# A bound on the row numbers of 1662 gathers in a two-layer graph kernel, with rows beyond it passed over

## The chip, the cores and the metric

One Trainium2 chip, of which the kernel uses one core. The metric is the device time of one execution in microseconds (us); where several runs were made, their median. Engines are named as in the profile: PE (TensorE), DVE (VectorE), ACT (ScalarE), POOL (GpSimd), SP (SyncE, which here only issues DMAs).

## What is computed

A graph of 6250 nodes with 256 features each and 106250 edges (each edge has a source node `src` and a target node `dst`, sorted by `dst`). Two message-passing layers follow one another, each inside a residual and a layer norm:

```
x = layernorm(x + L0(x));   x = layernorm(x + L1(x))

L0:  agg[n] = mean of h[src] over the edges with dst == n
     out    = concat(h, agg) @ W.T + b
L1:  xp     = x @ W                                  # 8 heads of 32
     alpha  = leaky_relu(a_src[src] + a_dst[dst] + edge_attr @ ...)
     attn   = softmax of alpha over the edges of one dst
     out[n] = sum of xp[src] * attn over the edges with dst == n
     L1     = layernorm(x + out + bias) * gamma + beta
```

Every edge therefore needs one row of 256 floats of `x` in the first layer and one row of 264 floats of `xp` (256 and 8 logits) in the second, picked by the number in `src`. All those numbers lie between 0 and 6249, and the padding behind the last edge is 0.

## The kernel before

The edges are cut into 831 tiles of 128 (`USED`), one edge per partition. There are two phases, one per layer, with a barrier of all engines between them (L201). A third part of the program (`General`) runs only when the edges are not sorted closely enough; with these inputs it is branched over.

**Phase 0** (layer 0, from the start to about 1071 us). POOL issues one indirect DMA per tile (L256): it reads 128 row numbers from a column of `srcT` and fetches 128 rows of `x` into a slot of `ring`, which holds 8 slots of 4 tiles. Every fourth gather first waits on `summed` (`tiles_summed` in the profile's program), that PE is done with the slot's old rows. PE sums a tile with a matmul against a 0/1 matrix that DVE builds (`build_hot`, L561): two to four matmuls of 128x257 per tile (L451), accumulated in PSUM over the tiles of a block of 128 nodes. PE waits on `gathered[r]` once per four tiles. When a block closes, a chain of small steps on DVE, ACT and PE makes layer 0's output and the tables for layer 1 and SP stores them.

**Phase 1** (layer 1, from about 1072 us to the end). POOL again issues one indirect DMA per tile (L757), now from `xp_dram` into `rows`, which holds 60 tiles (`HELD`); every fifth gather waits that the tile 56 before it is summed. The tiles are handled in groups of 15 (`SPAN_TILES`): one group ahead of its sums a "front" of steps looks up the target logits, adds the source logits that came with the rows (L931, which waits on `gathered`), scans for the maxima (L935 to L956) and makes the weights; DVE multiplies the rows by them (`weigh`, L905), and PE sums them (L851).

On POOL's queue nothing but the gathers stands in either phase. Their order is the plain loop over the tiles. In the issuing code of both phases the only thing beside the gather is the wait:

```
for t in range(USED):
    b, r = t // BATCH, t // BATCH % SLOTS0
    if t % BATCH == 0:
        wait(pool, summed, BATCH * (b - SLOTS0 + 1))
    nc.gpsimd.indirect_dma_start(...).then_inc(gathered[r], 16)
```

Of the kernel before, what the change touches and what calls it, by code (L numbers as in the profile page):

```python
# [6 lines left out]
N, D, E, EDIM = 6250, 256, 106250, 64  # L7
# [57 lines left out]
def wait(engine, semaphore, value):  # L65

    if isinstance(value, int) and value <= 0:
        return
    engine.wait_ge(semaphore, value)
# [29 lines left out]
def gnn_kernel(nc, x, src, dst, edge_attr, w0, b0, w1, w_e, att_src, att_dst, att_edge, bias, gamma, beta, out):  # L99
    ctx = ExitStack()  # L100
    with ctx:
# [38 lines left out]
        def carve(*shape):  # L140
# [8 lines left out]
            if len(shape) == 3:  # L149
# [46 lines left out]
        turn_order = sorted([(CLOSES[c] + lag, c, kind) for c in range(BLOCKS)  # L196
                             for kind, lag in ((XT, TURN_X), (AGGT, TURN_AGG), (X1T, TURN_X1))])
        turn_no = {(kind, c): n for n, (_, c, kind) in enumerate(turn_order)}
        ends_at = {CLOSES[c]: c for c in range(BLOCKS)}

        with ExitStack() as phase:  # L201
# [27 lines left out]
            @block.gpsimd  # L229
            def _(pool):  # L230

                nc.gpsimd.iota(tile_no, [[P, CHUNKS]], base=0, channel_multiplier=1,
                               allow_small_or_imprecise_dtypes=True).then_inc(numbered, 1)
                nc.gpsimd.memset(ints[:, 0, 6, :], 0)
                nc.gpsimd.memset(ints[:, 1, 6, :], N)
                nc.gpsimd.memset(ints[:, 2, 6, :], N)
                nc.gpsimd.memset(ints[0:1, 2, 0, 0:1], -1).then_inc(blank, 1)
                nc.gpsimd.memset(ident[:, :], 0.0).then_inc(made, 1)
                pool.wait_ge(made, 1)
                nc.gpsimd.affine_select(out=ident[:, :], in_=ident[:, :], compare_op=ALU.not_equal, fill=1.0,  # L240
                                        base=0, pattern=[[-1, P]], channel_multiplier=1).then_inc(made, 1)
                nc.gpsimd.iota(iota[:, :], [[1, P]], base=0, channel_multiplier=0,
                               allow_small_or_imprecise_dtypes=True)
                nc.gpsimd.memset(ones[:, :], 1.0)
                nc.gpsimd.memset(v_edge[:, :], 0.0)
                nc.gpsimd.memset(ring[:, :, :, D:XROW], 1.0).then_inc(made, 1)

                for t in range(USED):
                    b, r = t // BATCH, t // BATCH % SLOTS0
                    if t == 0:  # L250
                        pool.wait_ge(prep_copied, 1)
                    if t == 4 * P:
                        pool.wait_ge(prep_copied, 2)
                    if t % BATCH == 0:
                        wait(pool, summed, BATCH * (b - SLOTS0 + 1))
                    nc.gpsimd.indirect_dma_start(  # L256
                        out=ring[:, r, t % BATCH, 0:D], out_offset=None, in_=x[:, :],
                        in_offset=bass.IndirectOffsetOnAxis(ap=srcT[:, t:t + 1], axis=0),
                    ).then_inc(gathered[r], 16)

            @block.sync
# [465 lines left out]
        with ExitStack() as phase:  # L727
# [23 lines left out]
            @block.gpsimd  # L751
            def _(pool):
                for t in range(USED):
                    b, r = t // STEP, t // STEP % SLOTS1
                    if t % STEP == 0:
                        wait(pool, summed, STEP * (b - SLOTS1 + 1))
                    nc.gpsimd.indirect_dma_start(  # L757
                        out=rows[:, t % HELD, :], out_offset=None, in_=xp_dram[:, :],
                        in_offset=bass.IndirectOffsetOnAxis(ap=srcT[:, t:t + 1], axis=0),
                    ).then_inc(gathered[r], 16)  # L760

            FETCHES = 16 * (GROUP + 1)
# [683 lines left out]
```

## Time and profile before

| | |
|---|---|
| median of 3 runs | 2174.34 us (2171.8 to 2175.24) |
| the profiled execution's own time | 2175.57 us |
| its span, first to last instruction | 2172.8 us |
| phase 0: first and last gather start | 11.9 and 1052.8 us |
| phase 1: first and last gather start | 1072.2 and 2111.7 us |
| PE busy | 1840.2 us (85%) |
| POOL busy | 1578.5 us (73%) |
| DVE busy | 943.3 us (43%) |
| granted TensorE clock, mean | 0.90 |

The profile is of one execution, 1.2 us above the median. Its span leaves out 2.8 us of that execution. "Busy" of PE is modelled and says little about how close PE is to its peak; "busy" of POOL for a gather is the time in which its descriptors are made, not the time in which the rows travel. For each group of instructions the page gives the idle time of the engine just ahead of them, and what ended most of it; "issue" there means that nothing the profile shows was waited for.

### The profile page before, as it was taken

To read this page: it belongs to the slowest core of one execution; us is meant where nothing else is said; L and a number is where in the kernel's file an instruction comes from. 1 tells how busy PE (TensorE), PEld (TensorE's weight loads), DVE (VectorE), ACT (ScalarE), POOL (GpSimd) and SP (SyncE) were. 2 spreads that over 40 slices of the span, in tenths; PEclk is the share of its full clock that TensorE was granted. 3 is DMA by queue.
4 is the path that set the end of the run, shared out by engine and by line. 5 is a ranking of instruction groups with operands and counts; after the bars stand their busy time and mean duration, and the time that the engine had idled before them with its cause. 6 is when DMAs were issued, how large, how long until landed. Compare 5 with 4: busy or idle time off the path is not lost.

```text
span 2172.8 us, 27467 instructions
## 1 busy us (share of the span) xinstructions
PE 1840.2 (85%) x8742; PEld 1511.9 (70%) x8742; DVE 943.3 (43%) x2462; ACT 479.0 (22%) x929; POOL 1578.5 (73%) x1677
## 2 busy tenths in 40 slices
PE   5998999999999999999657878887878878788885
PEld 4877777877877777778445767666666766666764
DVE  5221212121221212111236666766666766757765
ACT  1221212121211211121202222222222222222221
POOL 6777777777777777777577777777777777777760
PEclk9999999999999999999768888988878988888977
DMA  7555655565555555555345445555545545555540
GB/s 192 164 155 153 158 160 159 150 161 155 159 150 162 161 151 159 160 149 158 97 131 142 133 134 141 143 135 142 135 132 141 143 135 141 141 137 135 144 125 22
DMA packets 299640, 312.03 MB, mean 144 GB/s; under 512 B 190489, under 2 KB 246055, under 8 KB 299496
## 3 DMA queue, kind: packets, MB, share of 16 engines
q0 software_dynamic: 79776, 221.35, 37.0%
q1 hardware_dynamic: 218150, 87.19, 15.3%
q10 hardware_dynamic: 1570, 1.71, 0.3%
q8 instruction: 73, 1.20, 0.2%
q14 instruction: 71, 0.58, 0.1%
HBM read 282.60 MB, written 27.45 MB: 143 GB/s over the span
## 4 chain that ended last, share of the span: by engine, by line
PE 28%; DVE 14%; issue 3%; POOL 3%; ACT 2%; DMA 0%; DVEq 0%; POOLq 0%
PE bank L851 23%; DVE arena L905 3%; POOL arena L757 3%; PE bank L819 2%; PE bank L812 1%; DVE arena L893 1%; DVE bank L991 1%; DVE arena L997 1%; DVE arena L995 1%; ACT L865 1%; DVE arena L1019 1%; DVE arena L1017 1%; DVE bank L1014 1%; ACT bank L873 1%; DVE arena L919 1%
## 5 line engine op out<-in xcount | busy, mean ns | idle before, releaser
L757 POOL DMA_INDIRECT arena<-xp_dram,srcT x831 | 787.6, 948 | 271.4 <-issue 239.8
L256 POOL DMA_INDIRECT arena<-in_x,srcT x831 | 789.0, 949 | 261.8 <-issue 233.0
L851 PE MATMUL bank<-arena 128*128 128x264 f32 x2622 | 733.1, 432 | 40.5 <-DVE arena L905 40.5
L451 PE MATMUL bank<-arena 128*128 128x257 f32 x2622 | 671.3, 395 | 48.6 <-DMA arena<-in_x,srcT 46.9
L851 PEld LDWEIGHTS bank<-arena 128*128 128x128 f32 x2622 | 537.5, 215 | 143.1 <-issue 48.5
L451 PEld LDWEIGHTS bank<-arena 128*128 128x128 f32 x2622 | 487.2, 196 | 126.0 <-DMA arena<-in_x,srcT 62.8
L561 DVE TENSOR_TENSOR arena<-bank,relS 128x300 f32<-128x300 f32 x208 | 97.1, 468 | 516.8 <-PE bank L451 515.3
L905 DVE TENSOR_TENSOR arena<-arena,bank 128x1280 f32<-128x1280 f32 x167 | 244.7, 1465 | 0.0
L387 PEld LDWEIGHTS bank<-v_edge,arena 128*128 128x128 f32 x832 | 115.4, 201 | 8.6 <-issue 2.5
L387 PE MATMUL bank<-v_edge,arena 128*128 128x16 f32 x832 | 105.6, 260 | 2.1 <-DVEq L617 2.1
L893 DVE TENSOR_TENSOR arena<-bank,relS 128x375 f32<-128x375 f32 x167 | 89.9, 539 | 17.7 <-PE bank L851 17.1
L496 ACT COPY arena<-bank 128x512 f32<-128x512 f32 x104 | 60.6, 583 | 136.9 <-PE bank L375 136.9
L488 ACT COPY arena<-bank 128x256 f32<-128x256 f32 x147 | 54.8, 373 | 162.2 <-PE bank L395 161.8
L812 PE MATMUL bank<-ident,arena 128*128 128x128 f32 x224 | 42.0, 319 | 51.1 <-DVE arena L919 51.1
L819 PEld LDWEIGHTS bank<-arena 128*128 128x128 f32 x448 | 65.7, 215 | 25.8 <-ACT arena L861 15.3
L395 PE MATMUL bank<-ident,arena 128*128 128x128 f32 x294 | 62.9, 297 | 23.7 <-ACT arena L518 23.6
L672 DVE BATCH_NORM_STATS2 arena<-bank 128x6 f32<-128x256 f32 x49 | 21.2, 432 | 137.4 <-PE bank L427 137.4
L861 ACT COPY arena<-bank 128x512 f32<-128x512 f32 x56 | 32.5, 581 | 202.3 <-PE bank L812 195.6
L812 PEld LDWEIGHTS bank<-ident,arena 128*128 128x128 f32 x224 | 31.4, 163 | 65.1 <-DVE arena L919 60.2
L395 PEld LDWEIGHTS bank<-ident,arena 128*128 128x128 f32 x294 | 35.1, 148 | 59.3 <-ACT arena L518 37.4
L819 PE MATMUL bank<-arena 128*128 128x32 f32 x448 | 63.0, 288 | 14.5 <-ACT arena L861 8.6
L865 ACT ACT_TABLE_LOAD x55 | 70.6, 1283 | 1.0
(147 smaller groups left out, 1501.1 us busy)
## 6 DMA issues: line engine op xcount, KB each, us to landing
arena<-in_edge_attr SPq DMA_DIRECT2D x51, 512.0 KB
arena<-adst_dram SPq DMA_DIRECT2D x896, 1.0 KB
arena<-in_x,srcT POOLq DMA_INDIRECT x831, 2.8
arena<-xp_dram,srcT POOLq DMA_INDIRECT x831, 2.8
arena<-seg_dram SPq DMA_DIRECT2D x56, 192.0 KB
xp_dram<-arena SPq DMA_DIRECT2D x49, 132.0 KB
x_bias_dram<-arena SPq DMA_DIRECT2D x49, 128.0 KB, 2.3
x_beta_dram<-arena SPq DMA_DIRECT2D x49, 128.0 KB, 2.8
```

Of the source, the lines that this page charges most:

```text
L256: nc.gpsimd.indirect_dma_start(out=ring[:, r, t % BATCH, 0:D], out_offset=None, in_=x[:, :], in_offset=bass.IndirectOffsetOnAxis(ap=srcT[: ...
L387: last = nc.tensor.matmul(AE[:, 16 * q:16 * (q + 1)], edgeT[:, half, P * j:P * (j + 1)], v_edge[:, :], start=True, stop=True)
L395: last = nc.tensor.transpose(TURN[:, P * k:P * (k + 1)], source[:, P * k:P * (k + 1)], ident[:, :])
L451: last = nc.tensor.matmul(SUM[c % 2][:, 0:D + 1], strips[:, t % STRIPS, at:at + P], ring[:, r, t % BATCH, 0:D + 1], start=(t == OPENS[c]), ...
L561: nc.vector.tensor_tensor(strips[:, part, LEAD_IN:LEAD_IN + REACH], CONST[:, 0:REACH].unsqueeze(1).to_broadcast([P, BATCH, REACH]), relS[: ...
L757: nc.gpsimd.indirect_dma_start(out=rows[:, t % HELD, :], out_offset=None, in_=xp_dram[:, :], in_offset=bass.IndirectOffsetOnAxis(ap=srcT[: ...
L812: last = nc.tensor.transpose(TR[:, P * g:P * (g + 1)], hot[:, QUAD * g:QUAD * (g + 1), :].rearrange("p t w -> p (t w)"), ident[:, :])
L819: last = nc.tensor.matmul(LOOK[:, QUAD * HEADS * g:QUAD * HEADS * (g + 1)], hotT[:, P * g:P * (g + 1)], windows[:, p, g, :], start=True, s ...
L851: last = nc.tensor.matmul(SUM[c % 2][:, 0:XROW], strips1[:, t % SPAN_TILES, at:at + P], rows[:, t % HELD, :], start=(t == OPENS[c]), stop= ...
L865: nc.scalar.activation(powers, below, ACT.Exp).then_inc(powers_ready, 1)
L893: nc.vector.tensor_tensor(strips1[:, at:at + n, LEAD_IN:LEAD_IN + REACH], CONST[:, 0:REACH].unsqueeze(1).to_broadcast([P, n, REACH]), relS ...
L905: nc.vector.tensor_tensor(v, v, w.unsqueeze(3).to_broadcast([P, n, HEADS, C]), ALU.mult).then_inc(weighted, 1)
```

## The change

Both gathers get a bound for the row number, 6249 (`N - 1`), and the flag that a number beyond it is no error: such a row is passed over. Nothing else is touched. Since no number lies beyond 6249, the same rows are fetched as before.

```
@@ phase 0, L256
                     nc.gpsimd.indirect_dma_start(
                         out=ring[:, r, t % BATCH, 0:D], out_offset=None, in_=x[:, :],
                         in_offset=bass.IndirectOffsetOnAxis(ap=srcT[:, t:t + 1], axis=0),
+                        bounds_check=N - 1, oob_is_err=False,
                     ).then_inc(gathered[r], 16)
@@ phase 1, L757
                     nc.gpsimd.indirect_dma_start(
                         out=rows[:, t % HELD, :], out_offset=None, in_=xp_dram[:, :],
                         in_offset=bass.IndirectOffsetOnAxis(ap=srcT[:, t:t + 1], axis=0),
+                        bounds_check=N - 1, oob_is_err=False,
                     ).then_inc(gathered[r], 16)
```

In the built program the order of the instructions on every engine is what it was. Two things differ on POOL. Ahead of each of the 1662 gathers stands a register move that puts 6249 into a register of POOL's sequencer, and the gather names that register and no longer carries the mark that reports an error. And where a gather waited on a semaphore, the wait now stands on the register move ahead of it. The gathers of the branched-over general part are left as they were. In the changed file the gather of phase 1 stands at L758, all behind the first one moved by a line.

## Rows read from the trace of the kernel before

**Rows 1.** The page, part 5: groups of POOL and PE.

```profile
L757 POOL DMA_INDIRECT arena<-xp_dram,srcT x831 | 787.6, 948 | 271.4 <-issue 239.8
L256 POOL DMA_INDIRECT arena<-in_x,srcT x831 | 789.0, 949 | 261.8 <-issue 233.0
L851 PE MATMUL bank<-arena 128*128 128x264 f32 x2622 | 733.1, 432 | 40.5 <-DVE arena L905 40.5
L451 PE MATMUL bank<-arena 128*128 128x257 f32 x2622 | 671.3, 395 | 48.6 <-DMA arena<-in_x,srcT 46.9
```

**Rows 2.** Timeline of POOL, 1050 to 1075 us: start, duration, instruction, [idle before].

```profile
1050.26 0.94 POOL L256 DMA_INDIRECT arena<-in_x,srcT  x1 [0.30 <-issue]
1051.51 0.95 POOL L256 DMA_INDIRECT arena<-in_x,srcT  x1 [0.30 <-issue]
1052.76 0.95 POOL L256 DMA_INDIRECT arena<-in_x,srcT  x1 [0.31 <-issue]
1072.21 0.95 POOL L757 DMA_INDIRECT arena<-xp_dram,srcT  x1 [18.51 <-POOLq L201]
1073.47 0.94 POOL L757 DMA_INDIRECT arena<-xp_dram,srcT  x1 [0.30 <-issue]
```

**Rows 3.** Line L256 alone: ns min/median/max, first and last start.

```profile
L256 POOL DMA_INDIRECT arena<-in_x,srcT x831: 942/946/1830, 11.9 to 1052.8; - x167
...
  PE bank L451: 19.8, 65
```

**Rows 4.** Line L757 alone.

```profile
L757 POOL DMA_INDIRECT arena<-xp_dram,srcT x831: 942/946/1126, 1072.2 to 2111.7; - x167
```

**Rows 5.** Line L851 alone: the sums of phase 1 on PE.

```profile
L851 PE MATMUL bank<-arena x2622: 386/386/789, 1107.6 to 2156.6; 128*128 128x264 f32 x188
```

**Rows 6.** Line L931 alone: idle time of DVE until the gathers of phase 1 landed.

```profile
  DMA arena<-xp_dram,srcT: 23.4, 5
```

**Rows 7.** Line L201, the barrier between the phases: what POOL's sequencer (POOLq) did.

```profile
L201 POOLq DRAIN  x1: 19219/19219/19219, 1038.7 to 1038.7; - x1
```

**Rows 8.** Line L727, the barrier behind phase 1.

```profile
L727 POOLq DRAIN  x1: 24101/24101/24101, 2097.7 to 2097.7; - x1
```

**Rows 9.** Line L775: a DMA of SP behind a register move.

```profile
L775 SPq MOVE arena<-adst_dram x896: 29/29/38, 1072.8 to 2116.4; - x180
```

**Rows 10.** Line L240: a register move of POOL that carries a wait.

```profile
L240 POOLq MOVE  x1: 29/29/29, 1.9 to 1.9; - x1
```

**Rows 11.** Groups of POOL by line and shape: busy us, mean ns, idle before.

```profile
L246 POOL MEMSET arena<- 128x256 f32 x1 | 0.3, 311 | 0.0
L240 POOL TENSOR_SCALAR_AFFINE_SELECT ident<-ident 128x128 f32<-128x128 f32 x1 | 0.3, 292 | 0.2 <-POOL ident L238 0.2
L242 POOL IOTA iota<- 128x128 f32 x1 | 0.2, 238 | 0.0
...
L234 POOL MEMSET arena<- 128x128 int32 x1 | 0.2, 195 | 0.0
...
L245 POOL MEMSET v_edge<- 128x16 f32 x1 | 0.1, 111 | 0.0
...
L237 POOL MEMSET arena<- 1x1 int32 x1 | 0.1, 88 | 0.0
```

**Rows 12.** The page, part 3: the queue of the gathers.

```profile
q0 software_dynamic: 79776, 221.35, 37.0%
```

More of the change, by code:

```diff
@@ L258, in _ @@
                         in_offset=bass.IndirectOffsetOnAxis(ap=srcT[:, t:t + 1], axis=0),
+                        bounds_check=N - 1, oob_is_err=False,
                     ).then_inc(gathered[r], 16)
@@ L759, in _ @@
                         in_offset=bass.IndirectOffsetOnAxis(ap=srcT[:, t:t + 1], axis=0),
+                        bounds_check=N - 1, oob_is_err=False,
                     ).then_inc(gathered[r], 16)
```

## The prediction

> **What bounds the kernel now.** I began with the costliest groups. POOL makes 831 gathers in each phase at 948 or 949 ns, and sits idle 262 and 271 us just ahead of them, of which 233.0 and 239.8 us are "issue": nothing is waited for [rows 1]. The timeline shows how regular this is: a gather of 0.94 or 0.95 us, 0.30 us idle, the next [rows 2]. Line L256 alone says the same: shortest 942 ns, median 946, from 11.9 to 1052.8 us [rows 3]; L757 runs from 1072.2 to 2111.7 us with the same median [rows 4]. So the pace is 1040.9 / 830 = 1.254 us per gather in phase 0 and 1039.5 / 830 = 1.252 us in phase 1. The 65 times that a wait of L256 is put down to PE cost 19.8 us, that is 0.30 us each, just the gap that is there anyway [rows 3]: the ring of tiles never holds POOL up. POOL runs without a break at the pace of the making of descriptors.
>
> Who follows it? In **phase 0** PE waits 46.9 us for gathered rows, with 671.3 us of sums beside that and other matmuls between [rows 1]. PE is thus held by the gathers, with under 5% to spare, and the last of the phase's work ends some 18.5 us behind the last gather [rows 2]. Phase 0 lasts as long as 831 gathers do. In **phase 1** the picture is different. PE's first sum starts at 1107.6 us, 35.4 us behind the first gather; its last ones at 2156.6, 44.9 us behind the last gather, which starts at 2111.7 [rows 4, 5]. PE falls behind by 9.5 us over the phase, so from its start to its end it is the work behind the gathers, not the gathers, that sets the pace, though by 1% alone. DVE waits for gathered rows 5 times, 23.4 us together [rows 6], and PE's idle time ahead of the sums is put down to DVE's multiplication, 40.5 us [rows 1]. So a gather that takes x ns longer costs 831x in phase 0 and 831x less 9.5 us in phase 1; one that takes x ns less gives 831x in phase 0, up to the 46.9 us that PE waits, and next to nothing in phase 1.
>
> **The change, part by part.** No instruction moves, no byte more or less travels. Three things can change the gather's pace of 1.25 us.
>
> *The register moves.* 1662 are added. One takes 29 ns, on SP's sequencer [rows 9] and on POOL's [rows 10]: 831 x 29 ns = 24.1 us a phase if they stood bare. They are covered by POOL's work, if its sequencer runs ahead of it, and a row tells: the sequencer reached the barrier behind phase 0 (its drain) at 1038.7 us, while the last gather only started at 1052.8 [rows 3, 7]. That is 14.1 us, or 11 gathers, ahead. Behind phase 1 it was at 2097.7, 14.0 us ahead of the last gather [rows 4, 8]. Against 1.25 us per gather the move takes 2% of the sequencer's time. I cost it at nothing; the cover is gone if the gather has to wait for its register only when its turn comes.
>
> The Trainium skill, "Advanced Engine Details and Errata", section "Sequencer and Instruction Queues", says that the sequencer carries out control instructions itself and pushes the others into a queue, 8 deep for GpSimd, behind which it can go on reading. By that rule the moves cost nothing as well; of the depth this trace shows 11 gathers and not 8, and the trace decides.
>
> *The waits.* Where a gather waited for a slot, the register move now does, and the sequencer stands still there instead of queueing the gather. Queued behind it on POOL are the gathers alone; those waiting for them are PE in phase 0 and DVE's L931 in phase 1. What it costs hangs on whether the slot is free by the time the sequencer reads the move, 14 us early. In phase 1 the tile 56 before was gathered 56 x 1.252 = 70.1 us earlier and its sum is through at most some 52 us behind its gather (44.9 us at the end, with a few us for the swing of blocks): some 18 us to spare. Even if the sequencer stops for a moment it has 11 gathers queued to live on. Where a move with a wait does stand bare, the one ahead of L240 left POOL idle for 0.2 us [rows 10, 11]. I cost the waits at nothing too.
>
> *The check itself.* No row shows a gather with a bound, so its cost is bounded from rows of POOL that handle elements. Below, it is nothing, if the bound is compared anyway, or in a side task that the 946 ns cover. Above stands a compare and select of one number after the other: L240 compares and fills 128 elements per partition in 292 ns, L234 only fills as many in 195 ns and L242 counts them in 238 ns [rows 11]. The compare and select of 128 is thus worth 54 ns (against L242) to 97 ns (against L234). In between lies a check that handles several numbers at once. A step of a plain fill costs (111 - 88) / 15 = 1.5 ns (L245 with 16 elements against L237 with 1) [rows 11]. The 128 numbers need 8 steps if 16 of them go in one, as 16 partitions' worth: 12 ns. Or 16 steps, one for each of the 16 DMA engines: the queue of the gathers moved 79776 packets, 48 per gather, 3 for each engine [rows 12], so each gather is cut into 16 parts: 16 x 1.5 = 23 ns. That it is cheaper than before (a gain) is not excluded: the mark that reports an error goes, and with it any work that hung on it; see the rivals.
>
> I take 17.5 ns, the middle of 12 and 23, since the gather's duration hardly varies (942 to 946 ns, and the same for rows of 1024 and of 1056 bytes [rows 3, 4]), which speaks for fixed steps and against a loop with a branch for each row. Phase 0: 831 x 17.5 ns = 14.5 us. Phase 1: 14.5 - 9.5 = 5.0 us. Sum 19.5 us. Against the profiled execution's own time, 2175.6 us (span 2172.8 and 2.8 around it), that is 2195.1; that execution lies 1.2 us above the median, so the **median should be 2194 us**, slower by 0.9%. With 6 ns it would be 2180 (5 us in phase 0, nothing in phase 1), with 40 ns 2174.3 + 33.2 + 23.7 = 2231.
>
> **The rivals.** About 0.2%, 4.3 us, is what a measurement of this kernel can tell from no change; that is 5 ns per gather in phase 0.
>
> *Nothing happens.* The compare is made whether a bound is given or not, or is hidden, and the moves are hidden: 2174. For it: the sequencer's 14 us, and that POOL may well have a limit of its own (the size of the table) that it compares with now. Against it: 5 ns is very little for an operand more in a routine that is wholly exposed, 0.95 us out of each 1.25.
>
> *Number by number.* The check is a compare and select for each of the 128 numbers: 54 ns gives 44.9 + 35.4 = 80 us, 2255; 97 ns gives 80.6 + 71.1 = 152 us, 2326. For it: 946 ns are 7.4 ns per row, so there is room for a loop over the rows in it. Against it: the steady duration. The Trainium skill, "GPSIMD Engine Reference", section "Performance pitfalls for Q7 kernels", puts compare and select at 1.03 to 2.03 cycles per element at the core's 1.2 GHz; by that rule 128 numbers one by one would be 110 to 217 ns, and the estimate 2348 to 2526.
>
> *Faster.* The report of an error is what cost time: each gather looks at the end whether one is to be reported, and with the mark gone it does not. The gap of 0.30 us between gathers, in which nothing is waited for [rows 2], is where such work would sit. It decides as soon as it saves more than the check adds. A net 23 ns less gives 19 us in phase 0, 2155; 56 ns and more give the whole 46.9 us that PE waits, 2127, and phase 1 stays.
>
> *The sequencer loses its lead.* If a gather that names a register can't be queued ahead, the move and its 0.2 us of restart [rows 11] come bare: between 29 ns (24.1 + 14.6 = 39 us, 2213) and 200 ns (166 + 157 = 323 us, 2497). Against it: SP does the same pair (move, DMA) without trouble, though on another kind of DMA [rows 9].
>
> **How the numbers follow.** Chances: the forecast (6 to 40 ns, 2180 to 2231) 0.30; nothing 0.27; number by number, or between it and the forecast, 0.19; faster 0.15; lead lost, or a check beyond 107 ns, 0.09. The range goes from 2160 to 2330: it holds the first three and a small gain of up to 14 us (0.04 of the 0.15) and 0.01 of the last; 0.19 stays out. The forecast's own range is 2180 to 2231. Faster 0.15, same 0.27, slower 0.30 + 0.19 + 0.09 = 0.58.
>
> **What would show it.** The median of L256 and of the second gather (now L758): 946 + 17 = 963 ns would bear me out if the gap stays 0.30 us; 946 and 0.30 mean nothing happened; 1000 to 1043 ns mean number by number; a gap under 0.30 or a duration under 942 ns the faster case; a gap of 0.33 or more the sequencer. That the moves are covered shows in the drain of L201: 14 us ahead of the last gather still. PE's wait for L256's rows should grow from 46.9 us by about the time lost in phase 0, and PE should end phase 1 about 40 us behind the last gather, not 44.9. I am wrong if the gather's duration doesn't change, or if phase 1 loses as much as phase 0, which would mean that its 9.5 us of room are not there.

## The result and the profile after

| | before | after |
|---|---|---|
| median of 4 runs | 2173.07 us | 2258.14 us (2257.2 to 2258.69) |
| ratio | | 1.0391 (95%: 1.0373 to 1.0409) |
| the profiled execution, its span | 2175.57, 2172.8 | 2257.64, 2254.9 |

The change makes the kernel slower by 3.9%, 85 us by the medians and 82.1 by the spans. The costliest groups of the page answer to [rows 1]:

```profile
L758 POOL DMA_INDIRECT arena<-xp_dram,srcT x831 | 833.0, 1002 | 271.1 <-issue 238.8
L256 POOL DMA_INDIRECT arena<-in_x,srcT x831 | 834.3, 1004 | 261.7 <-issue 235.2
L853 PE MATMUL bank<-arena 128*128 128x264 f32 x2622 | 743.3, 437 | 37.3 <-DVE arena L907 37.2
L452 PE MATMUL bank<-arena 128*128 128x257 f32 x2622 | 686.6, 402 | 72.5 <-DMA arena<-in_x,srcT 70.0
```

A gather takes 54 or 55 ns more in the mean (948 and 949 before), and the idle time ahead of the gathers is what it was. The lines alone show it sharper, and show the new register moves (POOLq is POOL's sequencer); they answer to [rows 3] and [rows 4], and the drain to [rows 7]:

```profile
L256 POOLq MOVE  x831: 29/29/29, 10.9 to 1082.0; - x167
L256 POOL DMA_INDIRECT arena<-in_x,srcT x831: 994/1000/1815, 11.8 to 1097.9; - x167
```

```profile
L758 POOLq MOVE  x831: 29/29/29, 1116.4 to 2186.0; - x167
L758 POOL DMA_INDIRECT arena<-xp_dram,srcT x831: 995/1002/1181, 1117.2 to 2202.0; - x167
```

```profile
L201 POOLq DRAIN  x1: 19827/19827/19827, 1083.3 to 1083.3; - x1
```

The last move of phase 0 starts 15.9 us ahead of the gather it belongs to (1082.0 against 1097.9) and the drain 14.6 us ahead, 14.1 before. So the moves and the waits on them are covered. The timeline of POOL at the end of phase 0, to be held against [rows 2], has the same gap of 0.30 us:

```profile
1096.61 1.00 POOL L256 DMA_INDIRECT arena<-in_x,srcT  x1 [0.30 <-issue]
1097.91 1.00 POOL L256 DMA_INDIRECT arena<-in_x,srcT  x1 [0.30 <-issue]
1117.19 1.00 POOL L758 DMA_INDIRECT arena<-xp_dram,srcT  x1 [18.28 <-POOLq L201]
1118.49 1.00 POOL L758 DMA_INDIRECT arena<-xp_dram,srcT  x1 [0.30 <-issue]
```

Where the 82.1 us of the spans lie can be added up from first and last starts:

| stretch | before | after | difference |
|---|---|---|---|
| first to last gather of phase 0 | 1040.9 | 1086.1 | +45.2 |
| last gather of phase 0 to first of phase 1 | 19.4 | 19.3 | -0.1 |
| first to last gather of phase 1 | 1039.5 | 1084.8 | +45.3 |
| last gather to the end | 61.1 | 52.9 | -8.2 |

The last row shrinks with PE's delay behind the gathers, which falls from 44.9 us [rows 4, 5] to 36.5 us (2238.5 - 2202.0):

```profile
L853 PE MATMUL bank<-arena x2622: 386/386/787, 1153.3 to 2238.5; 128*128 128x264 f32 x188
```

and DVE now waits for gathered rows of phase 1 17 times in place of 5 [rows 6] (line L933 alone):

```profile
  DMA arena<-xp_dram,srcT: 55.0, 17
```

### The profile page after: what moved, and what is told of

The parts are those of the page before. It is cut to its first block, busy times and chain, and to the rows that moved or that the text cites. A ratio compares the mean times of both kernels' runs of the same rounds, so it can differ in the third digit from the quotient of the medians.

```text
span 2254.9 us, 29129 instructions
## 1 busy us (share of the span) xinstructions
PE 1877.5 (83%) x8742; PEld 1535.4 (68%) x8742; DVE 943.2 (42%) x2462; ACT 479.3 (21%) x929; POOL 1669.2 (74%) x1677
## 3 DMA queue, kind: packets, MB, share of 16 engines
q0 software_dynamic: 79776, 221.35, 36.3%
## 4 chain that ended last, share of the span: by engine, by line
PE 24%; DVE 11%; POOL 8%; issue 4%; DMA 2%; ACT 1%; POOLq 0%; DVEq 0%
PE bank L853 19%; POOL arena L758 8%; DVE arena L907 2%; DMA arena<-xp_dram,srcT 2%; PE bank L821 1%; PE bank L814 1%; DVE bank L993 1%; DVE arena L999 1%; DVE arena L997 1%; DVE arena L895 1%; DVE arena L1021 1%; DVE arena L1019 1%; DVE bank L1016 1%; ACT L867 1%; PE bank L833 0%
## 5 line engine op out<-in xcount | busy, mean ns | idle before, releaser
L758 POOL DMA_INDIRECT arena<-xp_dram,srcT x831 | 833.0, 1002 | 271.1 <-issue 238.8
L256 POOL DMA_INDIRECT arena<-in_x,srcT x831 | 834.3, 1004 | 261.7 <-issue 235.2
L853 PE MATMUL bank<-arena 128*128 128x264 f32 x2622 | 743.3, 437 | 37.3 <-DVE arena L907 37.2
L452 PE MATMUL bank<-arena 128*128 128x257 f32 x2622 | 686.6, 402 | 72.5 <-DMA arena<-in_x,srcT 70.0
L853 PEld LDWEIGHTS bank<-arena 128*128 128x128 f32 x2622 | 542.7, 217 | 142.5 <-issue 46.1
L452 PEld LDWEIGHTS bank<-arena 128*128 128x128 f32 x2622 | 497.0, 200 | 157.0 <-DMA arena<-in_x,srcT 90.1
L895 DVE TENSOR_TENSOR arena<-bank,relS 128x375 f32<-128x375 f32 x167 | 90.0, 540 | 17.5 <-PE bank L853 17.5
L814 PE MATMUL bank<-ident,arena 128*128 128x128 f32 x224 | 42.3, 321 | 51.5 <-DVE arena L921 51.5
L821 PEld LDWEIGHTS bank<-arena 128*128 128x128 f32 x448 | 64.2, 211 | 25.8 <-ACT arena L863 18.2
L396 PE MATMUL bank<-ident,arena 128*128 128x128 f32 x294 | 63.5, 299 | 20.8 <-ACT arena L519 20.7
L827 PE MATMUL bank<-ident,arena 128*128 128x128 f32 x56 | 18.2, 326 | 72.5 <-DVE arena L937 72.5
L396 PEld LDWEIGHTS bank<-ident,arena 128*128 128x128 f32 x294 | 35.4, 149 | 56.4 <-ACT arena L519 34.6
```

Source lines behind the costliest of these rows:

```text
L256: nc.gpsimd.indirect_dma_start(out=ring[:, r, t % BATCH, 0:D], out_offset=None, in_=x[:, :], in_offset=bass.IndirectOffsetOnAxis(ap=srcT[: ...
L396: last = nc.tensor.transpose(TURN[:, P * k:P * (k + 1)], source[:, P * k:P * (k + 1)], ident[:, :])
L452: last = nc.tensor.matmul(SUM[c % 2][:, 0:D + 1], strips[:, t % STRIPS, at:at + P], ring[:, r, t % BATCH, 0:D + 1], start=(t == OPENS[c]), ...
L758: nc.gpsimd.indirect_dma_start(out=rows[:, t % HELD, :], out_offset=None, in_=xp_dram[:, :], in_offset=bass.IndirectOffsetOnAxis(ap=srcT[: ...
L814: last = nc.tensor.transpose(TR[:, P * g:P * (g + 1)], hot[:, QUAD * g:QUAD * (g + 1), :].rearrange("p t w -> p (t w)"), ident[:, :])
L821: last = nc.tensor.matmul(LOOK[:, QUAD * HEADS * g:QUAD * HEADS * (g + 1)], hotT[:, P * g:P * (g + 1)], windows[:, p, g, :], start=True, s ...
```

## The experiments

Two edits came together, the bound and the flag that makes a number beyond it no error, and with the bound came the moves. The first three runs take them apart. Each ratio is to runs of the kernel before that were made beside that experiment; their medians lie between 2168.67 and 2170.63 us, a little under the 2173.07 above. The edits are shown against the changed kernel where nothing else is said.

**The bound without the flag.**

```
-                        bounds_check=N - 1, oob_is_err=False,
+                        bounds_check=N - 1,
```

> The bound stays, the flag goes: both gathers carry the bound 6249, and a row number beyond it is an error again. Theory A (the check of the bound is what costs 54 ns per gather): 1000 ns per gather, gap 0.30, 2258 us as in the change. Theory B (the passing over costs, the code that must be able to leave a row out): between 946 and 1000 ns, the time nearer to 2173.

Measured: 2277.82 us, ratio to before 1.0498 (1.0478 to 1.0518). Line L256 alone:

```profile
L256 POOL DMA_INDIRECT arena<-in_x,srcT x831: 1007/1012/1816, 11.6 to 1107.8; - x167
```

Neither number was expected. The bound costs without the flag too, which is the core of theory A, but it costs 66 ns (1012 less 946 [rows 3]) and not 54: with a bound, reporting is the dearer way and passing over the cheaper one, by 12 ns per gather. Theory B is out.

**The flag without the bound.**

```
-                        bounds_check=N - 1, oob_is_err=False,
+                        oob_is_err=False,
```

> The flag alone, no bound and no register moves: a row number beyond the table is no error. Theory A (the bound costs): 946 ns per gather, 2173 us. Theory B (the flag picks the dearer routine): 1000 ns, 2258 us. A third, that the report of errors costs something and its end was a gain hidden under the check's cost: under 942 ns, under 2170 us.

Measured: 2170.11 us, ratio 1.0004 (0.9989 to 1.002).

```profile
L256 POOL DMA_INDIRECT arena<-in_x,srcT x831: 942/946/1829, 11.2 to 1052.9; - x167
```

To the nanosecond what it was, though in the built program all 1662 gathers lose the mark that reports an error. Without a bound the end of the report is no gain, and the cost comes with the bound.

**The bound from a register that is set once per phase.**

```
+                limit = nc.alloc_register(ENGINE.Pool, "limit0")
+                pool.reg_mov(limit, N - 1)
...
-                        bounds_check=N - 1, oob_is_err=False,
+                        bounds_check=limit, oob_is_err=False,
```

> Bound and flag as in the change, but the register is set once per phase: 2 register moves in place of 1662, and the waits stand on the gathers again. Theory A (the check on POOL costs): as the change, 1000 ns and 0.30 us gap, 2258 us. Rival (the moves of 29 ns or the waits on them come bare): 831 x 29 ns = 24 us or more less in phase 0 and as much in phase 1, 2210 us.

Measured: 2255.12 us, ratio 1.0392 (1.0372 to 1.0412), where the change has 1.0391.

```profile
L257 POOL DMA_INDIRECT arena<-in_x,srcT x831: 994/999/1826, 10.8 to 1095.7; - x167
```

1660 moves fewer, the waits back on the gathers, and nothing is gained: theory A. The moves are hidden, as the drain said.

**What the 54 ns go by: the number of rows, or the gather?** This kernel leaves out rows.

```
+                    elif t % 4 == 1 and t >= 32:
+                        nc.gpsimd.indirect_dma_start(
+                            out=ring[0:64, r, t % BATCH, 0:D], out_offset=None, in_=x[:, :],
+                            in_offset=bass.IndirectOffsetOnAxis(ap=srcT[0:64, t:t + 1], axis=0),
+                            bounds_check=N - 1, oob_is_err=False,
+                        ).then_inc(gathered[r], 16)
...
```

> Leaves out rows, so that its time says nothing of the kernel: once the slots are filled, gathers of phase 0 take only the first 64 or 32 rows of a tile and those of phase 1 the first 16 or 96, each size by turns without and with the bound (and flag), on lines of their own. Theory 1 (the check goes number by number, 54 ns / 128 = 0.42 ns each): with minus without is 40 ns at 96 rows, 27 at 64, 13 at 32, 7 at 16. Theory 2 (a fixed cost per gather: the operand, a second branch of the routine): 54 ns at every size. Theory 3 (in steps of 16 rows and a fixed part): in between, on a straight line that doesn't pass through 0.

Measured, each line alone (the one run took 2142.24 us, which says nothing of the kernel): in phase 0 L257 and L262 (64 rows, without and with the bound), L268 and L273 (32 rows); in phase 1 L781 and L786 (16 rows), L792 and L797 (96 rows).

```profile
L257 POOL DMA_INDIRECT arena<-in_x,srcT x200: 906/910/917, 53.9 to 1027.0; - x100
...
L262 POOL DMA_INDIRECT arena<-in_x,srcT x200: 957/962/1097, 55.2 to 1028.2; - x100
...
L268 POOL DMA_INDIRECT arena<-in_x,srcT x200: 877/881/1068, 56.4 to 1029.4; - x100
...
L273 POOL DMA_INDIRECT arena<-in_x,srcT x199: 913/913/1065, 57.6 to 1025.7; - x199
...
L781 POOL DMA_INDIRECT arena<-xp_dram,srcT x193: 853/857/1027, 1123.8 to 2063.7; - x193
...
L786 POOL DMA_INDIRECT arena<-xp_dram,srcT x193: 899/903/1048, 1124.9 to 2064.9; - x193
...
L792 POOL DMA_INDIRECT arena<-xp_dram,srcT x193: 926/930/1105, 1126.1 to 2066.1; - x193
...
L797 POOL DMA_INDIRECT arena<-xp_dram,srcT x192: 974/978/1035, 1127.4 to 2062.4; - x192
```

With minus without: 46 ns at 16 rows, 32 at 32, 52 at 64, 48 at 96, and 54 to 56 at 128 in the change. Theory 1 asked for 7 at 16 rows and is out; most of the price does not go with the rows. The 32 does not fit a straight line. Gathers of four kinds follow one another here, so a part of one could be counted to its neighbour; that is not shown. A run with one size only is further down.

**Does it matter whether rows are passed over?** With a bound of 3124 about half of the rows are passed over. The edit in phase 0 is shown; phase 1 has the same once its 60 slots are filled.

```
-                        bounds_check=N - 1, oob_is_err=False,
+                        bounds_check=N // 2 - 1 if t >= SLOTS0 * BATCH else N - 1, oob_is_err=False,
```

> Once the slots are filled, the bound is 3124, so that about half of the rows are passed over and old ones stand in their place; the output is not the reference's. Theory (a fixed cost for a gather with a bound, whatever it finds): 1000 ns and 0.30 us gap as in the change, 2258 us, with half of the bytes. Rival (each row passed over needs work of its own, or saves its descriptor): a duration well off 1000 ns, by 64 rows x 0.4 ns = 26 ns or more either way.

Measured: 2260.85 us in the one run, 1003 and 1000 ns per gather. The groups of POOL and the queue of the gathers:

```profile
L256 POOL DMA_INDIRECT arena<-in_x,srcT x831 | 833.1, 1003 | 262.2 <-issue 232.3 <-PE bank L452 20.7 <-ACT srcT L472 9.2
L758 POOL DMA_INDIRECT arena<-xp_dram,srcT x831 | 831.2, 1000 | 275.2 <-issue 241.8 <-POOLq L201 22.1 <-PE bank L853 11.3
```

```profile
q0 software_dynamic: 79776, 116.54, 19.5%
```

In this run the price is the same whether rows are passed over or not. The bytes fell from 221.35 MB [rows 12] to 116.54, the packets not at all, and the time not either: the transfers themselves are not what the kernel waits for.

**Each phase alone.**

```
@@ phase 0 only: the gather of phase 1
-                        bounds_check=N - 1, oob_is_err=False,
@@ phase 1 only: the gather of phase 0
-                        bounds_check=N - 1, oob_is_err=False,
```

> Bound and flag in phase 0 alone. Theory (a gather of phase 0 sets the pace there): 831 x 54 ns = 45 us over the kernel before, that is 2.1%, the last gather of phase 0 45 us later, phase 1 as before. Rival (part of it is swallowed by the slack of the ring): under 40 us.

> Bound and flag in phase 1 alone. Theory (the work behind the gathers has 8 to 10 us of its own delay, which slower gathers eat first): 45 us less 8 to 10 is 35 to 37 us, 1.65%. Rival (both phases are held by POOL alike): 45 us, 2.1%.

Measured: phase 0 alone 2212.42 us, ratio 1.0193 (1.0175 to 1.0211), by which it costs 38 to 46 us; phase 1 alone 2210.87 us, ratio 1.0184 (1.0167 to 1.0201), 36 to 44 us. Phase 0 bears its theory out: its last gather starts at 1096.4 us, 44 later than before. In the kernel with the bound in phase 0 alone, L256 and L758:

```profile
L256 POOL DMA_INDIRECT arena<-in_x,srcT x831: 994/998/1822, 12.2 to 1096.4; - x167
...
L758 POOL DMA_INDIRECT arena<-xp_dram,srcT x831: 942/946/1063, 1115.9 to 2154.7; - x167
```

Phase 1 comes out between theory (35 to 37) and rival (45). The two ratios together make 3.8%, within the intervals the whole 3.9% of the change.

**A quarter of it in phase 1**, to see how much is swallowed there.

```
-                        bounds_check=N - 1, oob_is_err=False,      (phase 0)
-                        bounds_check=N - 1, oob_is_err=False,      (phase 1)
+                        **(dict(bounds_check=N - 1, oob_is_err=False) if t % 4 == 0 else {}),
```

> Bound and flag on every fourth gather of phase 1 alone: 208 x 54 ns = 11.2 us more work for POOL. Theory (8 to 10 us of it are swallowed): 1 to 4 us over the kernel before, the last gather 11 us later and the end nearly where it was. Rival (POOL holds phase 1 throughout): 11 us, 0.5%.

Measured: 2180.89 us, ratio 1.0045 (1.0029 to 1.006): 6 to 13 us, where 1 to 4 were expected. The rival's 11 us is the nearer one. Most of the room of 9.5 us on which the prediction counted is not there, and other traces show it. From the first gather of phase 1 to the end it is 1100.6 us in the profile of before, from which the 9.5 us were read; but where phase 1 carries no bound in other kernels it is 1096.7 (the flag alone), 1094.6 (phase 0 only, its span of 2210.5 less 1115.9 us) and 1094.4 us (gathers of 16 rows in phase 0, below). The profile of before has a late finish, PE 44.9 us behind the last gather [rows 4, 5]; in the kernel with the bound in phase 0 alone it is 39.5 (2194.2 against 2154.7):

```profile
L852 PE MATMUL bank<-arena x2622: 386/386/787, 1151.3 to 2194.2; 128*128 128x264 f32 x188
```

Against 1094.4 to 1096.7 us, the 1137.7 us of phase 1 in the change are 41 to 43 us more, of 45.3 that the gathers add: the room is 2 to 4 us. Read the prediction's way, as the last delay of PE's sums behind the gathers less the first, that kernel has 39.5 - 35.4 = 4.1 us. Why the profile of before finished later is not shown. The runs of the kernel before that were made beside this experiment lie between 2167.67 and 2176.75 us, so its own swing is as large as the room that was counted on.

**Faster gathers.** The prediction also said what a faster gather would bring: 46.9 us at most in phase 0, nothing in phase 1. These kernels leave out rows: once the slots are filled, a gather fetches 16 of its 128. The edit of phase 0 is shown, against the kernel before; that of phase 1 does the same to `rows`, from tile 60 (`HELD`) on. Phase 1 comes first.

```
+                    n = P if t < SLOTS0 * BATCH else 16
                     nc.gpsimd.indirect_dma_start(
-                        out=ring[:, r, t % BATCH, 0:D], out_offset=None, in_=x[:, :],
-                        in_offset=bass.IndirectOffsetOnAxis(ap=srcT[:, t:t + 1], axis=0),
+                        out=ring[0:n, r, t % BATCH, 0:D], out_offset=None, in_=x[:, :],
+                        in_offset=bass.IndirectOffsetOnAxis(ap=srcT[0:n, t:t + 1], axis=0),
```

> No bound anywhere. The same in phase 1, once its 60 slots are filled: 771 x 89 ns = 69 us less work for POOL. Theory (in phase 1 the work behind the gathers sets the pace): no gain, within 5 us of 2173, and POOL waits for the slots. Rival (POOL sets the pace of phase 1 too): 2105 to 2115 us.

Measured: 2168.16 us, ratio 0.9994 (0.9978 to 1.0009). L758 and L852 alone:

```profile
L758 POOL DMA_INDIRECT arena<-xp_dram,srcT x831: 830/837/964, 1071.2 to 2085.4; - x167
...
  PE bank L852: 77.1, 63
```

```profile
L852 PE MATMUL bank<-arena x2622: 385/386/788, 1106.6 to 2149.6; 128*128 128x264 f32 x188
```

Theory: nothing is gained. POOL ends up waiting for slots (77.1 us, up to 5.4 at a time), and PE ends 64.2 us behind the last gather. Phase 1 lasts 1094.7 us, as with gathers of 946 ns. So its own pace and that of the gathers lie within 4 us of each other over more than a thousand: faster gathers bring nothing, slower ones cost nearly all of their time.

Now phase 0:

> No bound anywhere. Once the ring is filled, each gather of phase 0 fetches 16 rows in place of 128 and leaves the others as they are (the output is not the reference's); such a gather took 857 ns where it was measured, 89 ns less. Theory of the prediction (PE has 46.9 us of waits to give and no more): 2173 - 47 = 2126 us, POOL then waits for tiles_summed. Rival (PE closes up further, since its waits are spread and other waits go with them): 799 x 89 ns = 71 us, 2102 us.

Measured: 2085.65 us, ratio 0.9614 (0.9582 to 0.9646), 84 us less. Both expectations were too small, the rival's only because it counted on gathers of 857 ns. A gather took 837 ns here, and PE did not hold POOL up:

```profile
L257 POOL DMA_INDIRECT arena<-in_x,srcT x831: 832/837/1827, 11.3 to 968.0; - x167
...
  PE bank L452: 23.8, 78
```

799 x 109 ns = 87 us: nearly all that POOL gains is the kernel's gain, and no wait is longer than the gap of 0.30 us. PE had more to give than its waits. The table by stretches, of before (60 to 1030 us) and of this kernel (60 to 950 us); columns: length, busy us of PE, PEld, DVE, ACT and POOL with their instructions, granted clock, DMA share, GB/s:

```profile
60.00:1030.00 970.00, 905.80 (x4552) 751.78 (x4551) 184.73 (x603) 190.80 (x464) 733.87 (x776) 0.96 0.57 157
```

```profile
60.00:950.00 890.00, 865.48 (x4557) 733.28 (x4557) 184.19 (x602) 191.09 (x464) 653.34 (x778) 1.00 0.29 71
```

For the same number of matmuls PE is busy 40 us less, at a granted clock of 1.00 (its level of 2.4 GHz throughout) against 0.96 (a mean over its two levels, 1.2 and 2.4). PE idles less here (3% of the stretch against 7%), and that goes with the higher clock; which of the two leads to the other is not shown. That it is not the smaller number of bytes shows in the kernel that passes over half of the rows: fewer bytes, gathers of 1000 ns, and 0.95 as in the change. The first row below is that kernel's, the second the change's:

```profile
60.00:1030.00 970.00, 884.67 (x4376) 732.71 (x4375) 178.02 (x581) 184.31 (x448) 743.20 (x745) 0.95 0.39 101
```

```profile
60.00:1030.00 970.00, 889.51 (x4370) 734.57 (x4369) 177.85 (x579) 183.95 (x447) 743.47 (x744) 0.95 0.56 151
```

A kernel in between points the same way: with gathers of 16 rows and the bound (879 ns, the next run) it has as few bytes as the kernel without the bound, but PE idles 4% of the stretch, the clock is 0.99, and PE is busy 14 us longer for the same matmuls:

```profile
60.00:980.00 920.00, 879.74 (x4563) 740.90 (x4564) 185.25 (x604) 191.51 (x466) 683.29 (x777) 0.99 0.28 69
```

**The check at 16 rows, one size only.** The kernel with gathers of 16 rows in phase 0, now with the bound on all of them; the edit is shown against that kernel.

```
+                        bounds_check=N - 1, oob_is_err=False,
```

> Gathers of 16 rows in phase 0, once the ring is filled, now with bound and flag on all gathers of phase 0 (rows are left out as in short0, which took 2085.7 us, with 837 ns per gather). Theory (the check is a fixed cost of a gather): 837 + 45 to 54 = 882 to 891 ns, 36 to 43 us over short0, 2122 to 2129 us. Rival (it goes by the number of rows, 0.42 ns each): 844 ns, 6 us over short0, 2091 us.

Measured: 2117.39 us, ratio to before 0.9763 (0.9746 to 0.9779), 32 us over the kernel with 16 rows and no bound.

```profile
L257 POOL DMA_INDIRECT arena<-in_x,srcT x831: 875/879/1574, 11.8 to 1000.7; - x167
```

879 - 837 = 42 ns at 16 rows, against 52 to 56 at 128. The expectation was 45 to 54, so a little is missing, but the rival's 7 ns are out. Some 42 ns are paid at 16 rows already, and 10 to 14 ns go with the other 112 rows, about 0.1 ns each. What the 42 ns are spent on inside POOL no run shows; it stays open. In every kernel with a bound the gather also names a register, so the comparing is not told from the reading of that register. Nor is one step told from several: 16 steps of 2.6 ns, an estimate (42 / 16), would fit as well as one of 42 ns.

## Why the prediction was right or wrong

**What bounds the kernel: right.** POOL's gathers set the pace of phase 0: their median rose by 54 ns, 831 x 54 = 44.9 us, and the phase by 45.2.

**The moves and the waits at nothing: right**, shown by the drain 14.6 us ahead and by the register that is set once, where 1660 moves fewer change nothing. The lead of 11 gathers stays in the changed kernel too (14.6 us at 1.31 us each). The Trainium skill, "Advanced Engine Details and Errata", section "Sequencer and Instruction Queues", has a depth of 8 for GpSimd's queue; the trace shows a longer lead, and the trace decides.

**The check itself: wrong, and this is the step that failed.** The prediction took 17.5 ns for it, "the middle of 12 and 23", from a count of steps of a plain fill; measured are 54. The ends of its bounds, 0 and 97 ns, did hold it. The reason for the choice was that the gather's duration hardly varies, which "speaks for fixed steps and against a loop with a branch for each row". That was right as far as it goes: most of the cost does not go with the rows. But a cost that is fixed need not be small: 42 ns are there at 16 rows already, where the prediction had 12 to 23 in all. The rows used to size it (fills, a compare and select) priced elements; no row of before shows a gather with a bound. With 54 ns the prediction's own sum is 44.9 + 35.4 = 80 us, against 82.1 in the spans and 85 in the medians. So one term was mis-sized by a factor of three, and it carries nearly the whole miss. Two smaller slips change nothing: 16 steps of 1.5 ns are 24 ns and not 23, and the range's end of 2330 us answers to a check of 99 ns and not 107 (2174.3 + 1662 x 0.099 - 9.5 = 2329). The 0.2 us of idle time ahead of L240 is put down in [rows 11] to POOL's own L238 and not to the move, so it was no price of a restart.

**The rival "number by number" gives the right time for a wrong reason.** It had 54 ns and 2255 us, and 2258 was measured. That is luck: a check of one number after the other would cost 7 ns at 16 rows, and 42 were measured. The 1.03 to 2.03 cycles per element of the Trainium skill, "GPSIMD Engine Reference", section "Performance pitfalls for Q7 kernels", are likewise not what is at work here: the runs have about 0.1 ns per row between 16 and 128.

**The 9.5 us of room in phase 1: mis-sized.** It was read from one profile that ended late. The other kernels with unbounded gathers in phase 1 leave 2 to 4 us. In the change's own trace the delay behind the gathers fell from 44.9 to 36.5 us, where "about 40" was expected; the kernel with the bound in phase 1 alone puts that phase at 40 us by its ratio (36 to 44) and not at 35.

**PE's wait for phase 0's rows** was to grow by about the 45 us lost, and grew by 23 (46.9 to 70.0): its matmuls took 15 us more (671.3 to 686.6), at a clock of 0.95 against 0.96 in the stretch from 60 to 1030 us. Where the other 8 us come from is not shown.

**The limit on a gain in phase 0, "up to the 46.9 us that PE waits": wrong.** Gathers of 837 ns brought 84 us. Beside its waits PE's busy time fell too, by 40 us, at a clock of 1.00 against 0.96. That a faster gather brings nothing in phase 1 was right.

**The gain from the end of the report: not there.** The flag alone changes nothing (946 ns).

## What to carry to other kernels

Where the making of gathers' descriptors sets the pace, what an option adds to each gather is paid nearly in full: here 54 ns on top of 1254 for a bound that passes over, 66 for one that reports, nothing for the flag alone. When an option's cost has no row, size it by what it does per instruction as well as per element, and let the sum reach to the dearer of the two. Don't take an engine's idle time for all that it can give to a faster feed: here PE gave as much again in busy time, and its clock had been below its upper level. And read a slack from more than one profile, since a few us of late finish in a single one looked like room.

## What was not expected of the hardware

With a bound, reporting an excess is dearer than passing it over (1012 against 1000 ns). A gather of 16 rows takes 837 ns and one of 128 takes 946, both with a gap of 0.30 us behind them: so most of the price does not go with the rows (0.97 ns for each of the 112 more). Rows that are passed over save no packets (79776 with and without), though half of the bytes are gone. And with a faster feed PE did the same matmuls of phase 0 in 40 us less of busy time, at a granted clock of 1.00 against 0.96.
